# Mixture of experts after attention: from all experts on all tokens to the chosen (token, expert) pairs in sorted blocks

**Profile.** The page is one execution under the profiler, slowest core; times in us unless marked ns, Lnnn a source line. Parts: engine busy times, 40 slices in busy tenths (PEclk is TensorE's granted clock), DMA queues, the critical chain, the costliest instruction groups (busy, mean ns, idle before and its releaser), DMA issues.

```text
span 381.4 us, 9622 instructions
## 1 busy us (share of the span) xinstructions
PE 343.0 (90%) x3408; PEld 227.4 (60%) x3408; DVE 334.9 (88%) x846; ACT 222.0 (58%) x401; POOL 67.5 (18%) x62
## 2 busy tenths in 40 slices
PE   6576898899999999597999989999999999999990
PEld 3513455565656566336557767766776677677770
DVE  4999788989898998978797889989988999799996
ACT  4403466476667676547687564675567557655730
POOL 9919105000000000630320120010100010010103
PEclk9957899999999999989899999999999999999996
DMA  8371022001010102200000000000010000000010
GB/s 231 87 206 43 1 54 88 15 14 25 6 28 0 28 2 77 62 0 3 3 2 0 3 2 2 1 3 2 3 30 0 0 0 27 0 2 2 2 29 28
DMA packets 10280, 10.55 MB, mean 28 GB/s; under 512 B 772, under 2 KB 6916, under 8 KB 10248
## 3 DMA queue, kind: packets, MB, share of 16 engines
q1 hardware_dynamic: 8136, 5.92, 5.9%
q10 hardware_dynamic: 2112, 4.19, 3.8%
HBM read 6.96 MB, written 1.05 MB: 21 GB/s over the span
## 4 chain that ended last, share of the span: by engine, by line
PE 74%; DVE 18%; issue 3%; ACT 3%; POOL 1%; ACTq 0%; DVEq 0%; POOLq 0%
PE pO L1129 18%; PE pO L971 9%; PE pS L958 7%; PE pR L939 7%; PE pS L1105 6%; PE pS L1106 6%; PE pS L1107 6%; DVE nm L562 3%; DVE g_lo L749 2%; DVE nm_cols L575 2%; PE pS L982 2%; PE pS L907 2%; PE pS L913 1%; PE pO L1122 1%; PE pS L947 1%
## 5 line engine op out<-in xcount | busy, mean ns | idle before, releaser
L508 ACT ACTIVATE e_ring<-pS,lc 128x512 f32<-128x512 f32 x128 | 82.6, 689 | 53.5 <-PE pS L1107 51.4
L464 ACT ACTIVATE e_ring<-pS 128x512 f32<-128x512 f32 x128 | 74.7, 602 | 60.9 <-PE pS L958 59.5
L749 DVE TENSOR_TENSOR g_lo<-e_ring,g_hi 128x512 bf16<-128x512 f32 x128 | 85.5, 689 | 11.1 <-ACT g_hi L502 8.8
L562 DVE TENSOR_REDUCE nm<-pR 128x2 f32<-128x512 f32 x128 | 84.5, 685 | 9.4 <-PE pR L939 8.8
L1129 PE MATMUL pO<-w_hi,g_hi 128*128 128x128 bf16 x496 | 84.9, 219 | 1.7 <-DVE g_lo L749 1.6
L1129 PE MATMUL pO<-w_lo,g_hi 128*128 128x128 bf16 x496 | 84.8, 219 | 0.0
L1129 PE MATMUL pO<-w_hi,g_lo 128*128 128x128 bf16 x496 | 84.8, 219 | 0.0
L939 PE MATMUL pR<-kD,qT 128*128 128x512 bf16 x128 | 52.2, 409 | 8.4 <-DVE nm L562 8.4
L1129 PEld LDWEIGHTS pO<-w_hi,g_hi 128*128 128x128 bf16 x496 | 48.5, 98 | 5.7 <-DVE g_lo L749 2.7
L958 PE MATMUL pS<-qT,kD 128*128 128x256 bf16 x256 | 50.2, 279 | 1.0 <-ACT e_ring L464 0.9
L1129 PEld LDWEIGHTS pO<-w_hi,g_lo 128*128 128x128 bf16 x496 | 48.5, 98 | 3.5
(11 more groups left out here) (173 smaller groups left out, 505.5 us busy)
## 6 DMA issues: line engine op xcount, KB each, us to landing
kD<-kT SPq DMA_DIRECT2D x32, 64.0 KB, 2.1
wst<-w ACTq DMA_DIRECT2D x2, 1024.0 KB, 7.7
xT_f<-xT SPq DMA_DIRECT2D x4, 256.0 KB, 6.0
out<-o_sb SPq DMA_DIRECT2D x3, 256.0 KB, 2.3
lc<-late SPq DMA_DIRECT2D x1, 372.0 KB, 5.0
ec<-early SPq DMA_DIRECT2D x1, 259.0 KB, 2.8
out<-o_sb SPq DMA_DIRECT2D x2, 128.0 KB, 1.8
wst<-w ACTq DMA_DIRECT2D x2, 0.5 KB, 6.4
```

The lines of the kernel that those rows point to most:

```text
L464: nc.scalar.activation(e_ring[:, h // 2 % 4, h % 2].rearrange("p c t -> p (c t)"), pS[:, h % 2, :], ACT.Exp, scale=SCALE).then_inc(exp_don ...
L508: nc.scalar.activation(g_f[:, e % 2, m, :], pS[:, m, :], ACT.Gelu, bias=lc[:, b1:b1 + 1]).then_inc(gelu_done, 1)
L562: V.tensor_reduce(nm[:, tc, h:h + 2], pR[:, u % 2, :].rearrange("p (h t) -> p h t", t=T), AX_X, ALU.max, negate=True).then_inc(max_done, 1)
L749: V.tensor_tensor(g_lo[:, e % 2, m, :], g_f[:, e % 2, m, :], g_hi[:, e % 2, m, :], ALU.subtract).then_inc(g_split, 1)
```

**Timings so far.**

| what | value |
|---|---|
| time, median of 3 runs | 382.24 us (380.88 to 383.31) |
| span of the profiled execution | 381.4 us |
| TensorE busy | 343.0 us (90%) |
| VectorE busy | 334.9 us (88%) |
| ScalarE busy | 222.0 us (58%) |
| GpSimd busy | 67.5 us (18%) |
| share of TensorE in the chain that ended last | 74% |
| share of VectorE in that chain | 18% |
| moved by DMA | 10.55 MB |

**Reference program.**

```python
x = layernorm(x + attention(x))                      # 16 heads of 8, with rotation
logits = x @ Wg + bg                                 # 8 experts
top2_vals, top2_idx = top_k(logits, 2)
scores = softmax(top2_vals)
combine = sum_k scores[k] * one_hot(top2_idx[k], 8)
h = gelu(x @ W1[e] + b1[e])                          # for each expert e, 128 -> 512
y = h @ W2[e] + b2[e]                                # 512 -> 128
out = sum_e y[e] * combine[e]
x = layernorm(layer_norm(x + out, gamma, beta))
```

**Modification.** Only the chosen pairs, two for each token, go through an expert. The tokens are cut in two spans of 1,024. For each span, small matmuls against triangular matrices count the pairs of each expert and give each pair a slot, so that each expert's pairs are adjacent and begin at a multiple of 128. The 2,048 pairs of a span fill at most 23 blocks of 128 slots; all 23 are always computed. GpSimd writes the high and low bf16 rows of each token (512 bytes together) to its two slots in a DRAM buffer by 16 indirect DMAs per span, each for 128 rows. SyncE reads the buffer back by transposing DMAs, 4 blocks at a time, with features on partitions. TensorE reads from a packed word which expert a block has, and addresses the weights by that register. The bias of the hidden layer comes by a matmul, no longer in the activation. A block's output is copied from PSUM by ScalarE, written to DRAM, and fetched back per token by 16 indirect DMAs per span on GpSimd, once all blocks of the span are saved; VectorE multiplies by the two weights and adds. The DRAM buffers are filled with zeros early. The gate of the first 8 tiles moves to earlier attention steps, and the placing of span 0 into the last one. `SBLK` is 23, `BLOCKS` 46.

```diff
+SPANS = 2
+ST = NT // SPANS
+SBLK = 2 * ST + NE - 1
+BLOCKS = SPANS * SBLK
+SLOTS = SBLK * P
+GROUP = 4
+NGROUP = -(-SBLK // GROUP)
...
+G_RING, Y_RING = 3, 4
...
+        LAST = [["m12", "rank0"], ["m13", "oT0"], ["m14", "oT1"], ["m15"], ["attT"], ["shB"], ["pv0"], ["fc"],
+                ["x2"], [], ["pv1"], ["gate2"], [], [], [], ["pv2", "pv3"]]
+        LAST_VECTOR = ["m12", "place0", "m13", "oT0", "m14", "oT1", "m15", "nB", "n2", "shB", "fc", "gate2"]
+
+        TAIL = [["oT0", "oT1"], ["attT"], ["fc"], ["x3"], ["gate3"], ["cnt1"], ["rank1"]]
...
+            for k in range(SPANS):
+                sp.dma_start(xg[k].rearrange("(n p) d -> p n d", p=P),
+                             xhl[:, 0:1].rearrange("p n a d -> p n (a d)").to_broadcast([P, SBLK, 2 * D])).then_inc(emptied, 16)
...
+            def turn_in(k, g):
+                rows = group_blocks(g) * P
+                first = g * GROUP * P
+                if k:
+                    sp.wait_ge(h_mm, min(GROUP * (g + 1), SBLK))
+                sp.dma_start_transpose(xgT[:, g, :, 0:rows], xg[k][first:first + rows, :]).then_inc(turned_in[g], 16)
+            def save(b):
+                sp.wait_ge(y_saved, b + 1)
+                sp.dma_start(yg[b // SBLK][(b % SBLK) * P:(b % SBLK + 1) * P, :], y_sb[:, b % Y_RING, :]).then_inc(y_out[b % Y_RING], 16)
...
+            sp.wait_ge(sent[0], 16 * 2 * ST)
+            for g in range(NGROUP):
+                turn_in(0, g)
+            for b in range(BLOCKS):
+                save(b)
+                if b == SBLK - 3:
+                    sp.wait_ge(sent[1], 16 * 2 * ST)
+                    for g in range(NGROUP - 1):
+                        turn_in(1, g)
+                if b == SBLK:
+                    turn_in(1, NGROUP - 1)
...
+            def send(k):
+                pool.wait_ge(placed, k + 1)
+                pool.wait_ge(x1_lo, ST // CT * (k + 1))
+                for t in range(ST):
+                    for j in range(2):
+                        nc.gpsimd.indirect_dma_start(
+                            out=xg[k], out_offset=bass.IndirectOffsetOnAxis(ap=posu[:, k, j, t:t + 1], axis=0),
+                            in_=xhl[:, ST * k + t, :, :].rearrange("p a d -> p (a d)"), in_offset=None,
+                            bounds_check=SLOTS - 1).then_inc(sent[k], 16)
+            def fetch(k, t):
+                for j in range(2):
+                    nc.gpsimd.indirect_dma_start(
+                        out=y_got[:, t, j, :], out_offset=None, in_=yg[k],
+                        in_offset=bass.IndirectOffsetOnAxis(ap=posu[:, k, j, t:t + 1], axis=0),
+                        bounds_check=SLOTS - 1).then_inc(y_back[t], 16)
+            def saved_all(k):
+                for i in range(Y_RING):
+                    pool.wait_ge(y_out[i], 16 * len([b for b in range(SBLK * (k + 1)) if b % Y_RING == i]))
...
+            pool.wait_ge(emptied, 16 * SPANS)
+            deviation(0)
+            token_split(0)
+            deviation(1)
+            token_split(1)
+            deviation(2)
+            send(0)
+            gap_exponential(0, slice(0, ST))
+            token_split(2)
+            deviation(3)
+            token_split(3)
+            send(1)
+            gap_exponential(1, slice(ST, NT))
...
+            saved_all(0)
+            for t in range(CT):
+                fetch(0, t)
+            norm_deviation(0, 0, ALL_TILES)
+            for t in range(CT, ST):
+                fetch(0, t)
+            norm_deviation(0, 1, ALL_TILES)
+            norm_deviation(1, 0, ALL_TILES)
+            norm_deviation(1, 1, ALL_TILES)
+            pool.wait_ge(acc_done, ST)
+            saved_all(1)
+            for t in range(CT):
+                fetch(1, t)
...
+            def save(b):
+                act.wait_ge(y_mm, b + 1)
+                if b >= Y_RING:
+                    act.wait_ge(y_out[b % Y_RING], 16 * (b // Y_RING))
+                nc.scalar.activation(y_sb[:, b % Y_RING, :], pO[:, b % 2, 0:D], ACT.Copy).then_inc(y_saved, 1)
+            for b in range(BLOCKS):
+                act.wait_ge(h_mm, b + 1)
+                if b >= G_RING:
+                    act.wait_ge(g_split, b + 1 - G_RING)
+                nc.scalar.activation(g_f[:, b % G_RING, :], pS[:, b % 4, :], ACT.Gelu).then_inc(gelu_done, 1)
+                if by_act(b):
+                    if b >= G_RING:
+                        act.wait_ge(y_mm, b + 1 - G_RING)
+                    act.wait_ge(gelu_done, b + 1)
+                    nc.scalar.activation(g_hi[:, b % G_RING, :], g_f[:, b % G_RING, :], ACT.Copy).then_inc(g_hi_act, 1)
+                if b:
+                    save(b - 1)
...
+            def place(k, bank):
+
+                tiles = slice(ST * k, ST * (k + 1))
...
+                V.tensor_reduce(posf[:], hp[:], AX_X, ALU.add).then_inc(place_seq, 1)
+                dve.wait_ge(place_seq, 6 * k + 3)
+                V.tensor_copy(posu[:, k], posf[:]).then_inc(placed, 1)
...
+                V.tensor_copy(emap[:, k, :], mpf[:]).then_inc(mapped, 1)
...
+            def split_hidden(b):
+                slot = b % G_RING
+                if b >= G_RING:
+                    dve.wait_ge(y_mm, b + 1 - G_RING)
+                if by_act(b):
+                    dve.wait_ge(g_hi_act, ACT_HIGHS.index(b) + 1)
...
+                    V.tensor_copy(g_hi[:, slot, :], g_f[:, slot, :]).then_inc(g_hi_done, 1)
+                    dve.wait_ge(g_hi_done, DVE_HIGHS.index(b) + 1)
+                V.tensor_tensor(g_lo[:, slot, :], g_f[:, slot, :], g_hi[:, slot, :], ALU.subtract).then_inc(g_split, 1)
...
+            def combine(k, t):
+                n = ST * k + t
+                dve.wait_ge(y_back[t], 32 * (k + 1))
+                V.scalar_tensor_tensor(acc[:, n, :], y_got[:, t, 0, :], wt[:, 0, n:n + 1], x1[:, n, :], ALU.mult, ALU.add).then_inc(acc_half, 1)
+                dve.wait_ge(acc_half, n + 1)
+                V.scalar_tensor_tensor(acc[:, n, :], y_got[:, t, 1, :], wt[:, 1, n:n + 1], acc[:, n, :], ALU.mult, ALU.add).then_inc(acc_done, 1)
 
...
+            def expert_of(b):
+                k, i = b // SBLK, b % SBLK
+                if i == 0:
+                    pe.wait_ge(mapped, k + 1)
+                if i % NE == 0:
+                    expert["packed"] = pe.value_load(emap[0:1, k, i // NE:i // NE + 1], min_val=0, max_val=NE ** NE - 1)
+                return pe.snap((expert["packed"] >> (3 * (i % NE))) & (NE - 1), min_val=0, max_val=NE - 1)
...
+            def hidden(b, e):
+                k, g, i = group_of(b)
+                pe.wait_ge(turned_in[g], 16 * (k + 1))
+                if b >= 4:
+                    pe.wait_ge(gelu_done, b - 3)
+                bank = pS[:, b % 4, :]
+                hi, lo = (xgT[:, g, h, i * P:(i + 1) * P] for h in range(2))
+                mm(bank, b1_rows[:, bass.ds(e, 1), :].rearrange("p a h -> p (a h)"), ind[:], start=True, stop=False,
+                   skip_group_check=True)
                 for m in range(NM):
-                    blk = slice(m * P, (m + 1) * P)
-                    if not first:
-                        pe.wait_ge(gelu_done, NM * (n - 1) + m + 1)
-                    mm(pS[:, m, :], w1_hi[:, e, blk], x1T_hi[:, cols], start=True, stop=False)
-                    mm(pS[:, m, :], w1_lo[:, e, blk], x1T_hi[:, cols], start=False, stop=False)
-                    mm(pS[:, m, :], w1_hi[:, e, blk], x1T_lo[:, cols], start=False, stop=True).then_inc(h_mm, 1)
-            def output(c, e, first):
-                n = NE * c + e
-                if first and e == 0:
+                    out_m = bank[:, m * P:(m + 1) * P]
+                    for x, w in ((hi, w1_hi), (lo, w1_hi), (hi, w1_lo)):
+                        block_w = w[:, bass.ds(e, 1), m * P:(m + 1) * P].rearrange("p a h -> p (a h)")
+                        last = mm(out_m, block_w, x, start=False, stop=(m == NM - 1 and w is w1_lo), skip_group_check=True)
+                last.then_inc(h_mm, 1)
...
+            def output(b, e):
+                if b == 0:
                     pe.wait_ge(o_done, NB)
+                if b >= 2:
+                    pe.wait_ge(y_saved, b - 1)
+                bank = pO[:, b % 2, 0:D]
+                mm(bank, pick_q[:, 0:P], b2_rows[:, bass.ds(e, 1), :].rearrange("p a d -> p (a d)"), start=True, stop=False,
+                   skip_group_check=True)
+                pe.wait_ge(g_split, b + 1)
+                for m in range(NM):
+                    hid = slice(m * P, (m + 1) * P)
+                    for g, w in ((g_hi, w2_hi), (g_lo, w2_hi), (g_hi, w2_lo)):
+                        block_w = w[:, bass.ds(e, 1), m, :].rearrange("p a d -> p (a d)")
+                        last = mm(bank, g[:, b % G_RING, hid], block_w, start=False, stop=(m == NM - 1 and w is w2_lo),
+                                  skip_group_check=True)
+                last.then_inc(y_mm, 1)
...
+            e = expert_of(0)
+            hidden(0, e)
+            for b in range(BLOCKS):
```

(236 more changed lines are left out.)

337 lines of the change are left out of this document (155 added, 182 removed).

**Predicted.** The prediction took TensorE as the bound of the experts before and the engines as even after; experts beginning near 200 us, 97 us of blocks and 29 us of end sum to 326 us, range 302 to 364 us.

**Outcome.** New time over old: 1.049, so slower.

The kernel after takes 400.65 us (median of 4 runs, 399.99 to 401.4); the kernel before took 382.68 us beside it. The ratio is 1.049 with a 95% interval of 1.042 to 1.056: slower by 18 us. Executions of one kernel fall in two states up to 3% apart, and while the ratios compare only fast ones, the times are medians of all, which lie some 3 us above the fast ones in two experiments (plain DMAs at the end, 388.23 against 385.7 us, and at the start, 387.75 against 384.5 us).

A forecast was written before the change was run, and what follows sets the result against it.

The forecast's parts named there:

- the term of the blocks: Experts' stretch: 46 blocks at 2.1 us each take 97 us, so 79 us go.
- the start: Before the experts: 16 indirect writes and a transposed read make them begin near 200 us instead of 193.
- the end: After the last matmul: a write of 1.8 us, then 16 gathers at 1.2 us, partly beside the norms; 29 us.
- TensorE's work: Experts: a sorted block needs 29 units of 55 ns for 128 columns, 1.6 us on TensorE.
- The distance of the blocks: Experts: engines are even and each block passes through all of them, taken as 2.1 us per block.
- the way to a slower kernel: Experts: TensorE's address computing gives 3.6 us per block, experts 166 us, kernel 395 us; chance of slower 0.11.
- A steady rate: Experts' stretch: all 46 blocks were counted at the same 2.1 us, 97 us in all.
- The "some 25 us": Before span 0's experts: placing, starting in the last attention step, the indirect writes and transposed read need some 25 us.

**Why the prediction was wrong.**

The prediction added 326 us from experts that begin near 200 us, 97 us of blocks and 29 us of end. Measured: 215 us, 142 us and 41.5 us. The direction was wrong as well: 400.65 us against 382.68 us is slower, and faster was forecast. The step that failed most is the term of the blocks, 45 us short; the start was 15 us short and the end 12.5 us.

- **TensorE's work, right.** A block is 29 units of 55 ns, 1.6 us. With constant experts, blocks that wait for nothing take 1.61 us.
- **The distance of the blocks, mis-sized.** I took 2.1 us for a block to pass all engines; it was 2.52 us undisturbed. With the block's expert a constant in place of a number in a register it was 1.97 us, and the kernel took 379.67 us in place of 400.65 us. So some 20 register and address instructions for each block, in TensorE's own queue, cost 0.55 us a block and 21 us in all. I named this as the way to a slower kernel, at 3.6 us a block, 1.5 us more than the 2.1 us I took; it is real at a third of that. In the kernel before every expert was a constant.
- **A steady rate, missed.** I multiplied 46 by a distance. The real stretch holds 26 us more. 14.6 us of them are seven waits of TensorE for a low part. The two longest, 4.05 and 4.00 us, come because VectorE, in program order, was waiting for gathered rows of the first half's tokens (5.4 and 3.2 us), which GpSimd fetches one after another, the first of them late behind a deviation of the norms. One of 3.67 us comes from a low part that took 4.63 us in place of 0.69 us, beside four adds on GpSimd. Two of the smaller ones, 1.0 and 0.6 us, lie among the layernorm, gate and placing of the second half at the start. The lower clock after such waits adds little: a block took 2.95 us at a granted clock of 0.52.
- **The start, mis-sized.** I let the experts begin 7 us later than before, with 193 us for the kernel before; in truth its first hidden matmul was at 189.6 us, and they began 25 us later than that. The "some 25 us" for the writes and the transposed read were right: placing finished at 189.6 us, only then did 16 scatters begin at 1.3 us each, and the transposed read let TensorE begin at 215 us. What failed is when they begin. Attention itself ended 14.4 us later, which I had left out: 10 us of it in the sixth of its eight steps, and 4 us in the first two, where profiles of the same steps differed by up to 3 us; the last two steps come out even, 2 us less and 2 us more. In the sixth step the first layernorm, the gate and the last weight split now stand together. With the weight split moved to an earlier step it lasted 23.4 us in place of 28.6 us, against 18.2 us before; 3 us of the split's cost only moved there from the step behind it. With the first half's scatters replaced by plain DMAs of the same size, which leaves out the sorting, the 11 us of waiting were gone and the kernel took 387.75 us.
- **The end, right in kind, mis-sized.** I took 1.2 us for a gather, which no row of the kernel before shows (measured 1.3 us), and hid most of the norms beside them. The end was 41.5 us, not 29: the deviations of the norms stand between the gathers in GpSimd's queue, and the adding and norms of 8 tiles, 17 us of VectorE against 6 us before, are all at the end. With plain DMAs there, which leave out each token's own rows, the end was 28.4 us and the kernel took 388.23 us.

The main cause of the slower kernel: what was put around the experts costs 57 us, more than the 40 us that they became shorter. The largest part of it that a run took away are the indirect DMAs, issued one by one on GpSimd 1.3 us apart, at both ends of the experts, where TensorE has nothing else to do. With both sets replaced by plain DMAs the kernel took 375.4 us, 25.3 us less, and was 1.8% faster than before (interval 1.1 to 2.5%). Next to that stand the 21 us of register addresses, which alone also brought it 1.1% below the kernel before, and 14 us of longer attention. The change removes 103 us of matmuls by my count (176 less 73) and gets 40 us of them.

The Trainium skill, "DMA: Bandwidth & Descriptors", section "SWDGE vs HWDGE vs iDMA", says that DMAs of GpSimd are made by software that computes each descriptor, and that the hardware path of SyncE sets up faster. The trace agrees: an indirect DMA of 128 rows holds GpSimd for 1.0 us and starts 1.3 us after the one before, and 16 plain ones from SyncE went out in 7.44 us. How much of that is the path and how much the looking up of rows, no run here separates.

```profile
358.50 7.44 SPq L422 DMA_DIRECT2D kD<-yg  x16
```

**What to carry to other kernels.**

Routing work to fewer matmuls trades full, even matmuls for a chain of place, scatter, read, gather; count that chain where it stands bare, at the first block and after the last, before counting the matmuls saved. A queue that issues gathers should hold nothing else, and the last part should be small, since what comes back at the end can hide behind nothing. Where matmuls are 55 ns apart, address instructions in the same queue aren't free: count them for each matmul, and look whether a constant order would do.

**What the runs showed of the hardware.**

Some operations on VectorE stretched when GpSimd worked beside them. This is VectorE's low part, 0.69 us as a rule, in the kernel after:

```profile
266.17 4.63 DVE L960 TENSOR_TENSOR g_lo<-e_ring,g_hi 128x512 bf16<-128x512 f32 x1 [2.71 <-ACT g_hi L689]
```

and GpSimd in the same microseconds:

```profile
265.34 4.92 POOL L516 TENSOR_TENSOR wst<-x,lc 128x512 f32<-128x512 f32 x4
```

It ended only after GpSimd's four adds, and TensorE waited 3.67 us for it. The Trainium skill, "SBUF — State Buffer", section "SBUF: two separate sides", has the rule: VectorE and GpSimd share a pair of ports as an exclusive lock, and a VectorE operation with two SBUF inputs blocks against a GpSimd operation that reads SBUF. The trace agrees with it, in the times of the two operations; no run took the adds away. GpSimd's weight split was moved, though: a copy of 4 columns on VectorE took 2.91 us beside it and 0.17 us with the split in an earlier step. There two operations on 16 columns took 1.90 and 4.13 us, in place of 0.20 and 0.23 us. In these rows the loss follows what GpSimd has in hand and not the size of VectorE's operation.
